# Receivers' edge sums taken from the dense columns, ahead of the scatter

### Which function is being tuned?

```python
msg_in = concatenate([edge_emb, node_emb[senders], node_emb[receivers]])
h = silu(msg_in @ W1_msg + b1_msg)
node_messages = segment_mean(h @ W2_msg + b2_msg, receivers)
new = silu(concatenate([node_emb, node_messages]) @ W1_upd + b1_upd) @ W2_upd + b2_upd
x = layernorm(x + new)
...
# second layer, edges in both directions and a loop per node
seg_sum = segment_sum(concatenate([x[node_i], stf]), node_i); cnt = segment_sum(1, node_i)
neighbors_sum = relu(segment_sum(concatenate([x[node_j], ef, et]) @ W1.T + b1, node_i))
out = concatenate([neighbors_sum, seg_sum / max(cnt, 1)]) @ W2.T + b2
x = layernorm(x + out)
```

### Which lines change?

The edge rows of a lot are summed by receiver straight from the dense columns in SBUF, with one-hots of the receivers made for a dense piece (up to eight columns) by VectorE; an edge that isn't placed has a zero key. The sum of a lot is taken in four pieces, added up in SBUF (`xwin`) and added to the DRAM table by a DMA of its own. The dealt tiles sum only h by receiver, in one PSUM bank for both lots of a body; the second copy of a self tile's edge rows has its own sum (`self_sum`). The row's last two columns are a count for either sum, and the two columns that are zero in the lower parts are left out of the matmuls. A chunk's buffer comes free after the senders' sum rather than after the receivers'.

```diff
+DENSE_TILES = (4, 32, 40, 52, 60, 72, 80, 92)
+DENSE_WINDOWS = (19, 5, 7, 9, 11, 13, 15, 17)
...
                 def load_chunk(i, c):
-                        hold(sp, dst_summed, s, i, c - RG + 1)
+                        hold(sp, trans, s, i, CH * (c - RG) + CH + SRC_LAG + 1)
...
+                def add_x(s, i, body, q, use, n):
+                    b = pool.value_load(base_i[0:1, bass.ds(i * (2 * U) + (2 + 2 * body + q), 1)], min_val=0, max_val=N - 1)
+                    hold(pool, sums_taken, s, i, use + 1)
+                    hold(pool, dwin_added, s, i, 16 * n)
+                    pool.dma_start(acc1_dram[bass.ds(b, P), 0:W], xwin[:, q, :], accum_op=ALU.add).then_inc(dwin_added.sem, 16)
...
+                def dense_sum(s, i, use, m, k):
+                    r = k % DP
+                    nj = PIECES[r][1]
+                    wait(pe, dense_ready, s, i, m + 1)
+                    wait(pe, mid_ready, s, i, 2 * m + 2)
+                    wait(pe, sums_taken, s, i, use - 1)
+                    for j in range(nj):
+                        for a in range(PARTS):
+                            n = edge_cols(a)
+                            last = pe.matmul(sbk[use % 2][:, 0:n], dense_oh[:, j, :], row_part(dense_b[:, r, j, :], a, n),
+                                             start=(j == 0 and a == 0), stop=(j == nj - 1 and a == PARTS - 1))
+                    last.then_inc(sums_ready.sem, 1)
+
+                def edge_cols(a):
+                    return W if a == 0 else W - 2
...
                     def dst_sum(i, t):
-                        for a in range(PARTS):
-                            pe.matmul(db[q][:, 0:W], rcv, edge_part(t, a), start=(b == 0 and a == 0),
-                                      stop=(b == SELF and a == PARTS - 1), skip_group_check=True)
                         for a in range(PARTS):
-                            last = pe.matmul(db[q][:, HB:WH], rcv, h_part(t, a), start=False,
+                            last = pe.matmul(hb[u % 2][:, q * D:(q + 1) * D], rcv, h_part(t, a), start=(b == 0 and q == 0 and a == 0),
                                              stop=(b == SELF and a == PARTS - 1), skip_group_check=True)
-                        if b == SELF:
-                            for a in range(PARTS):
-                                last = pe.matmul(db[q][:, 0:W], rcv, edge_part(t, a),
-                                                 start=False, stop=True, skip_group_check=True)
...
+                    def self_sum(i, t, last_pass):
+                        for a in range(PARTS):
+                            n = min(edge_cols(a), W - 1)
+                            last = pe.matmul(sbk[use % 2][:, q * W:q * W + n], oh[:, c % RO, 1, :, k], edge_part(t, a, n),
+                                             start=(a == 0), stop=(a == PARTS - 1))
...
                     def src_sum_tile(i, t, last_pass):
+                            for j in range(NP):
+                                if DENSE_TILES[j] == 2 * b and (not last_pass or ("dense", u, j) in LAST_USES):
+                                    dense_sum(s, i, use_no(("dense", u, j), last_pass), NP * u + LEAD + j, dense_event(u, j)[1])
                         for a in range(PARTS):
+                            n = edge_cols(a)
...
                 def deal_places(part, s, i, l, half, par, q):
+                    dve.tensor_tensor(dkeys[:, par, q, :, :], deal_in[:, half, q, 2, 0:T].unsqueeze(2).to_broadcast([P, T, 2]),
+                                      placed[:, :].unsqueeze(2).to_broadcast([P, T, 2]), ALU.mult)
...
+                def dense_onehots(s, i, body, k):
+                    dve.tensor_tensor(dense_oh[:, 0:nj, :].rearrange("p j (x d) -> p j x d", d=2),
+                                      dkeys[:, body % U, q, j0:j0 + nj, :].unsqueeze(2).to_broadcast([P, nj, P // 2, 2]),
+                                      iota_n[:, :].rearrange("p (x d) -> p x d", d=2).unsqueeze(1)
+                                      .to_broadcast([P, nj, P // 2, 2]), ALU.is_equal).then_inc(dense_ready.sem, 1)
+
+                def add_dense(s, i, use, body, k):
+                    q, r = k // DP, k % DP
+                    wait(dve, sums_ready, s, i, use + 1)
+                    if r > 0:
+                        dve.tensor_tensor(xwin[:, q, :], xwin[:, q, :], sbk[use % 2][:, 0:W], ALU.add).then_inc(sums_taken.sem, 1)
+                        return
+                    wait(dve, dwin_added, s, i, 16 * body if first else 16 * (4 * (body - 1) - 1 + 3 * q))
+                    dve.tensor_copy(xwin[:, q, :], sbk[use % 2][:, 0:W]).then_inc(sums_taken.sem, 1)
...
+                            if w_ in DENSE_WINDOWS:
+                                j = DENSE_WINDOWS.index(w_)
+                                v = u if j else u + 1
+                                if busy or ("dense", v, j) in LAST_USES:
+                                    dense_onehots(s, i, *dense_event(v, j))
```

More of the change, by code:

```diff
@@ L44 @@
 HB = W
-WH = W + D + 2
-HW = D + 2
+WH = W + D
 ROWW = W + W // 2 + 1
@@ L77 @@
 PREFIX_TILE = (16, 68)
+DENSE_TILES = (4, 32, 40, 52, 60, 72, 80, 92)
+DENSE_WINDOWS = (19, 5, 7, 9, 11, 13, 15, 17)
+NP = len(DENSE_TILES)
+LEAD = NP + DP - 1
 USES = []
@@ L81 @@
         USES += [("prefix", _u, q) for q in range(2) if PREFIX_TILE[q] == 4 * _g]
+        USES += [("dense", _u, j) for j in range(NP) if DENSE_TILES[j] == 4 * _g]
         USES.append(("group", _u, _g))
+    USES.append(("self", _u, 0))
 NU = len(USES)
+FIRST_USES = []
+for _n, _pieces in enumerate(((0, 1, 2, 3), (4, 5), (6, 7), (8, 9, 10))):
+    FIRST_USES += [("prefix", _n // 2, _n % 2)] + [("dense", 0, m) for m in _pieces]
+NF = len(FIRST_USES)
 FAR_ROW = P * TB + P * 2 * T
-LAST_USES = [use for use in USES if use[0] == "group"]
+LAST_USES = [use for use in USES if use[0] in ("group", "self") or use[0] == "dense" and use[1] == 0 and use[2] <= DP]
 FAR = 8192.0
@@ L88 @@
 assert NL % (2 * U) == 0 and NCH % RG == 0 and NCH % RO == 0 and NU % 2 == 0
+assert NP == 2 * DP and NF + len(LAST_USES) == NU
 PARTS = 3
@@ L102, in use_step @@
         return u * TB + min(4 * n + 3, 2 * NB - 1) + SRC_LAG
-    return u * TB + PREFIX_TILE[n] + SRC_LAG
+    if kind == "self":
+        return u * TB + 2 * SELF + 1 + SRC_LAG
+    return u * TB + (PREFIX_TILE if kind == "prefix" else DENSE_TILES)[n] + SRC_LAG
 class Count:
@@ L366, in gnn_kernel @@
         dst_summed = count("dst_summed", NCH, credit=NCH)
-        dwin_saved = count("dwin_saved", 2 * U, extra=2, credit=4)
-        dwin_added = count("dwin_added", 32 * U, extra=32, credit=16)
+        end_saved = count("end_saved", U, extra=1, credit=1)
+        dwin_added = count("dwin_added", 64 * U, extra=32, credit=16)
+        dense_ready = count("dense_ready", NP * U)
         xdw_ready = [[count(f"xdw_ready{u}{q}", 16) for q in range(2)] for u in range(U)]
         keys_saved = [count(f"keys_saved{u}", 16, credit=16) for u in range(U)]
-        window_done = count("window_done", U)
         tabs_loaded = count("tabs_loaded", 0, extra=32)
@@ L416, in gnn_kernel @@
             ahead = sb("ahead", [P, T, NT], BF16, c=c1)
-            same = sb("same", [P, T, T2], BF16, c=c1)
+            same = ahead[:, :, 0:T2]
             deal_in = sb("deal_in", [P, 2, 2, 3, T2], BF16, c=c1)
@@ L430, in gnn_kernel @@
             dwin = sb("dwin", [P, 2, WH], c=c1)
-            unread = sb("unread", [P, 2 * D3], BF16, c=c1)
+            xwin = sb("xwin", [P, 2, W], c=c1)
+            dense_oh = sb("dense_oh", [P, DJ, P], BF16, c=c1)
+            iota_n = sb("iota_n", [P, P], BF16, c=c1)
+            dkeys = sb("dkeys", [P, U, 2, T, 2], BF16, c=c1)
             minp = sb("minp", [P, NLX], c=c1)
@@ L465, in use_no, with dense_event @@
                 if last:
-                    return 4 + LAST_USES.index(use)
-                return 4 + u // U * NU + USES.index((kind, u % U, n))
+                    return NF + LAST_USES.index(use)
+                return NF + u // U * NU + USES.index((kind, u % U, n))
+            def dense_event(u, j):
+                m = NP * u + LEAD + j
+                return m // NP, m % NP
             def x_chunk(t):
@@ L487, in _ @@
                 end = sweeps(sp, "sweep_end_sp")
-                for cnt in (oh_ready, copied, h_raw, pre_done, sums_taken, dst_summed, dwin_saved, base_saved, *keys_saved):
+                for cnt in (oh_ready, copied, h_raw, pre_done, sums_taken, dst_summed, trans, end_saved, base_saved, *keys_saved):
                     sp.sem_inc(cnt.sem, cnt.credit)
@@ L497, in load_raw @@
                             hold(sp, scattered[r], s, i, n * 16 * nj)
+                            hold(sp, dense_ready, s, i, NP * body + k - 2)
                         lot = i * (2 * U) + n
@@ L585, in _, with add_end @@
                 end = sweeps(pool, "sweep_end_pool")
-                pool.memset(dense[:, :, :, W - 2:W - 1], 1.0).then_inc(s_set, 1)
```

(99 more changed lines are left out.)

60 lines of the change are left out of this document (31 added, 29 removed).

### What does the profiler show before the change?

The page is one execution under the profiler, slowest core; times in us unless marked ns, Lnnn a source line. Parts: engine busy times, 40 slices in busy tenths (PEclk is TensorE's granted clock), DMA queues, the critical chain, the costliest instruction groups (busy, mean ns, idle before and its releaser), DMA issues. The chain is left out here.

```text
span 5023.0 us, 200421 instructions
## 1 busy us (share of the span) xinstructions
PE 4326.4 (86%) x82170; PEld 4270.7 (85%) x82170; DVE 3398.9 (68%) x5321; ACT 2726.3 (54%) x4626; POOL 2013.5 (40%) x1804
## 2 busy tenths in 40 slices
PE   3069999999999999999999999999995499888875
PEld 3069999999999999999999999999994488888874
DVE  3657676767777676767676767767544577777765
ACT  0156555656656565656565656656551177666650
POOL 0475554545545555555454554545501200000001
PEclk9789999999999999999999999999995599999985
DMA  9487676767767777777676776777631100000012
GB/s 389 161 277 240 222 232 214 238 224 234 234 208 239 227 244 238 236 229 240 221 231 219 241 227 218 230 226 241 224 113 36 33 9 9 10 10 9 9 25 59
DMA packets 466904, 894.49 MB, mean 178 GB/s; under 512 B 111927, under 2 KB 344689, under 8 KB 463649
## 3 DMA queue, kind: packets, MB, share of 16 engines
q1 hardware_dynamic: 368033, 600.01, 38.9%
q0 software_dynamic: 92880, 250.27, 14.7%
q10 hardware_dynamic: 5104, 31.08, 1.5%
HBM read 575.17 MB, written 306.04 MB: 175 GB/s over the span
## 5 line engine op out<-in xcount | busy, mean ns | idle before, releaser
L618 POOL DMA_INDIRECT dealt_dram<-dense,idx x1612 | 1828.9, 1135 | 1594.1 <-issue 1346.0
L674 ACT ACTIVATE tcopy<-bank 128x512 bf16<-128x512 bf16 x2600 | 1541.5, 597 | 1319.1 <-PE bank L798 1294.0
L752 PE MATMUL bank<-xin,oh 128*128 128x194 bf16 x7800 | 1146.6, 255 | 19.9 <-issue 16.9
L777 PE MATMUL bank<-xin,oh 128*128 128x194 bf16 x7644 | 1104.9, 253 | 0.2 <-issue 0.2
L726 PE MATMUL bank<-wa_parts,tcopy 128*128 128x64 bf16 x15600 | 890.9, 194 | 6.8 <-issue 6.8
L795 PE MATMUL bank<-ident_b,oh 128*128 128x128 bf16 x5200 | 753.1, 227 | 165.8 <-ACT tcopy L674 70.2
L917 DVE TENSOR_TENSOR oh<-keys,iota_slot 128x1280 bf16<-128x1280 bf16 x520 | 498.0, 958 | 572.2 <-PE bank L755 566.4
L1730 ACT ACTIVATE n_adj<-bank 128x512 bf16<-128x512 f32 x1040 | 595.0, 597 | 284.6 <-PE bank L1746 284.5
L777 PEld LDWEIGHTS bank<-xin,oh 128*128 128x128 bf16 x7644 | 679.8, 118 | 1.3 <-issue 0.3
L752 PEld LDWEIGHTS bank<-xin,oh 128*128 128x128 bf16 x7800 | 643.8, 121 | 23.2 <-issue 19.6
L723 PE MATMUL bank<-xdw,tcopy 128*128 128x64 bf16 x7800 | 658.1, 194 | 5.1 <-issue 5.1
(11 more groups left out here) (233 smaller groups left out, 8374.5 us busy)
## 6 DMA issues: line engine op xcount, KB each, us to landing
xin<-dealt_dram SPq DMA_DIRECT2D x520, 730.0 KB
dense<-edges SPq DMA_DIRECT2D x153, 768.0 KB
dense<-edges SPq DMA_DIRECT2D x51, 672.0 KB
dealt_dram<-src_sum ACTq DMA_DIRECT2D x8, 3650.0 KB, 59.5
dealt_dram<-dense,idx POOLq DMA_INDIRECT x1612
acc_dram<-dwin POOLq DMA_DIRECT2D x54, 130.0 KB
acc_dram<-src_sum SPq DMA_DIRECT2D x5, 1300.0 KB, 53.0
xdw<-xd_dram SPq DMA_DIRECT2D x52, 96.0 KB
```

The lines of the kernel that those rows point to most:

```text
L618: pool.indirect_dma_start(out=dealt[body % U], in_=dense[:, r, j, :], in_offset=None, out_offset=bass.IndirectOffsetOnAxis(ap=idx[:, body ...
L674: act.activation(tcopy[:, t % RT, :], tb[t % 2][:, 0:2 * P].bitcast(BF16), ACT.Copy)\
L752: pe.matmul(db[q][:, 0:W], rcv, edge_part(t, a), start=(b == 0 and a == 0), stop=(b == SELF and a == PARTS - 1), skip_group_check=True)
L777: last = pe.matmul(sbk[use % 2][:, b % 2 * W:(b % 2 + 1) * W], oh[:, c % RO, 0, :, k], edge_part(t, a), start=(q == 0 and a == 0), stop=(q ...
```

### What were the times without the change?

| | before |
|---|---|
| median of three runs | 5014.72 us |
| profiled execution | 5024.71 us |
| its span | 5023.0 us |
| PE busy | 4326.4 us (86%) |
| DVE busy | 3398.9 us (68%) |
| ACT busy | 2726.3 us (54%) |
| POOL busy | 2013.5 us (40%) |
| L752, receivers' edge matmuls | x7800 |
| L777, senders' edge matmuls | x7644 |

### What was predicted before the run?

The prediction took TensorE to bound the sweep over dealt tiles and summed 5015 - 285 + 90 + 35 + 10 = 4865 us, lowered to 4840 us for overlapping waits, range 4740 to 4950 us.

### Did it help?

New time over old: 0.9783, so faster.

The changed kernel takes 4905.82 us (median of four runs, 4904.89 to 4907.47) against 5013.38 us of the kernel before: ratio 0.9783, 95% interval 0.9766 to 0.98, 107.6 us less. The forecast was 4840 us.

A forecast was written before the change was run, and what follows sets the result against it.

The forecast's parts named there:

- TensorE sets the pace, and some 285 us leave it.: Sweep over dealt tiles: TensorE busy 95%; 702 us of edge matmuls removed, 430 us dense sums added, about 12 us saved.
- ScalarE's split of 1.9 us is too long for TensorE's lead of two tiles; 0.5 us at each of 208 pieces, 90 us.: Sweep's dense pieces: three steps shrink from 3.69 to 2.88 us, too short for split, copy and signals; some 90 us return.
- VectorE's added work, busy 84%, 35 us of waits; the start 10 us longer.: Sweep: one-hots and 208 additions raise VectorE from 70% to about 84%, 35 us of TensorE waits; start grows about 10 us.
- The rival that would have made the kernel slower: Sweep: VectorE's late one-hots hold TensorE about 12 us in each of 26 bodies, over 300 us: 5060 us; slower 0.08.
- the sum of what comes back: Sweep and start: 90 us of ScalarE waits, 35 us of VectorE waits and 10 us of start, set against 285 us leaving.
- cut from 4865 to 4840 us: Whole kernel: part of the waits were said to overlap, so the summed 4865 us was lowered to 4840 us.

### Why was the prediction right in kind, and its gain too large?

The main cause: TensorE sets the pace of the sweep over the dealt tiles. Its work fell by 22.2 us in every pass (one turn of the sweep's loop, two bodies), 289 us over 13 passes. But 17.3 us more of stops came up in a pass, some 225 us over 13, so that a pass went from 271.1 to 266.2 us only. Of these 17.3 us, 5.1 are waits on ScalarE's copy of the transposes, 4.7 are stops for which the profile shows no reason ("issue"), and 1.7 are waits on VectorE. A lower clock behind the stops makes some 4.8 more, an estimate worked out below, and about 1 us stays unexplained.

That the shorter tile (0.96 us for 1.23) brings stops of itself is shown by taking most of the receivers' edge matmuls out of the kernel before with nothing added: 674 us of work went, the kernel got 467 us faster, and 207 us came back.

The other terms of the measured 107.6 us: the first and the last pass do better than the middle (252.7 for 263.7 us, and 214.5 for 249.4 us), since the first dense pieces (up to eight dense columns each) are summed before the sweep and the last body has none; and 24 us were won in a stage that was not changed.

- *"TensorE sets the pace, and some 285 us leave it."* Right. The tile's step fell by 0.27 us as read. A dense piece costs 2.04 us, or 1.78 us where it has seven columns, 411 us for all 208 (430 said); the net is 289 us.
- *"ScalarE's split of 1.9 us is too long for TensorE's lead of two tiles; 0.5 us at each of 208 pieces, 90 us."* Right in kind, too large (and 208 times 0.5 is 104). The trace has tile steps of 1.37 to 1.61 us for 0.96 us at five of the eight pieces of a body; with the split cut in two halves all five went and the kernel took 4857.5 us, 48 us less. Of the other three pieces one costs nothing, one is hidden behind a wait on VectorE, and one, which waits for the edges' keys, stopped TensorE before as well (in a pass 9.0 us, then 11.4).
- *"VectorE's added work, busy 84%, 35 us of waits; the start 10 us longer."* Near. Its busy share is 76% from 2000 to 3000 us; the forecast's own numbers give 81% once the stops that it adds are counted in the time. With nearly all of the added work cut the kernel took 4874.1 us, 32 us less. The start is 7 us longer, which is less than the traces of all kernels differ there. The rival that would have made the kernel slower, late one-hots that hold TensorE, needed 12 us in a body; TensorE's waits on VectorE are 26 us in the whole sweep. (Its 5060 us had also been added up without the 90 us of ScalarE's waits.)
- *The step that failed:* the sum of what comes back held ScalarE, VectorE and the start alone. It left out TensorE's "issue" stops, although the trace of the kernel before showed them (39.7 us at the transposes alone, 600 to 3000 us). They grew from 95.1 to 148.7 us in the sweep. With 64 idle matmuls put ahead of the loop the kernel took 4827.9 us, 78 us less, and the stops came to 88.5 us and lay at other tiles. So their size hangs on the place of the program in TensorE's stream. That they grew because the shorter tile uses the program up faster (46 instructions a microsecond for 41), as I had supposed, is not borne out: with the 64 matmuls in both kernels they come to 86.2 us without the change and 88.5 us with it. The stops at the turn of the sweep's loop do grow with the change at either place (53.5 to 71.7 us, and 60.2 to 72.4 us); those inside the loop grow at one place and shrink at the other (41 to 76 us, and 25 to 15 us). The sum was then cut from 4865 to 4840 us for waits that overlap, which went the wrong way.
- *Not forecast:* 24 us less behind the sweep. Before, TensorE stopped 12 times for 2.4 us at the turn of the second layer's loop; these stops are gone in the changed kernel, and also in the kernel before with 64 matmuls put ahead of its sweep (4988.5 us, 25 less). That loop's code is the same; its place in the program is not.

The forecast time was 66 us too low, and in part it was luck that it was not further off: without the 24 us that it did not foresee, the gain would have been some 84 us, half of the 175 forecast.

With the 64 matmuls in both kernels the change is worth 4988.5 - 4827.9 = 161 us, and a pass falls from 271.2 to 259.8 us, so that 11 us come back in it, near the 10 us a pass that 90 and 35 us of waits make over 13 passes. So of the 17.3 us given back in a pass some 6 hang on the place of the program. This doesn't show that 161 us are the worth of the change alone: it is its worth at one other place, and 107.6 us is what it is worth at the place that it has.

What the stops are can be told from where they lie. Counted in TensorE's instructions, weight loads and the sequencer's own included, all 560 stops without a shown reason inside the sweep's loop, in the traces of the kernel before, the changed one and the six made from them, lie multiples of 256 apart, to within one or two. The 64 matmuls, 128 instructions with their weight loads, move this grid by half of 256. Taking the receivers' edge matmuls out of the kernel before moves the second layer's loop by 2304 instructions, nine times 256, and leaves its twelve stops where they were (27.3 us). The page's row of the queue that moves instructions in the changed kernel:

```profile
q8 instruction: 702, 11.50, 1.0%
```

That is 11.50 MB / 702 = 16.4 KB a packet. The Trainium skill, "Runtime: NRT & Kernel Launch", section "Instruction fetch mechanics", says that an engine's instructions come in blocks of 16 KiB, 256 instructions, fetched while the block before is executed, which agrees with the packets and with the grid. It calls the cost of a block's end "mostly hidden"; in this trace it isn't, with 148.7 us of stops in the sweep, those at the loop's turn included, and the measurement decides. It also says that a taken branch can force a fetch; the turn of the sweep's loop, 5.3 to 7.1 us each time, is in line with that. That the stops are waits for the next block is still inferred, since the profile gives no reason for them. Only some points of the grid stop: a pass has about 40, of which eight do so in five passes of twelve or more. Which ones, and for how long, stays open. With TensorE's program unchanged and a chunk's buffer given back to the loads later, as in the kernel before, more of them stop (16.9 us in a pass for 13.2), so the loads have a part in it. Why a shift of 64 matmuls helps the changed kernel's sweep and not that of the kernel before stays open too.

A granted clock of half, the lower of the two levels (1.2 GHz), follows the longer stops, as here behind one of 3.81 us (timeline of PE, then the engine-busy view with the granted clock, 0.50, third from the end):

```profile
1167.44 0.41 PE L852 MATMUL bank<-ident_b,oh 128*128 128x128 bf16 x2 [3.81 <-ACT tcopy L703]
...
1167.30:1170.60 3.30, 3.16 (x22) 2.95 (x23) 0.00 (x0) 1.40 (x4) 0.43 (x1) 0.50 0.93 365
```

It holds for 20.5 us of a pass, for 11.0 before; at half speed the 9.5 us more would cost about 4.8 us, the estimate used above.

### What carries over to other kernels?

When the engine that sets the pace gets less work, list every wait of the tile's other engines against the new, shorter step before counting the gain: a piece of work on another engine that fitted into the lead (1.9 us in two tiles of 1.23 us) may not fit any more, and cutting it in two is cheap. Count the engine's own stops of no shown cause too, and look whether they come at the same instruction in every pass; if they do, put a few idle instructions ahead of the loop and time both kernels again before judging the change, since here that moved one kernel by 78 us and the other by 25. One such shift shows that the place matters, not what the change is worth without it.

### What was not expected of the hardware?

64 matmuls more made a kernel 78 us faster (4905.8 to 4827.9 us), and the same 64 put ahead of one loop took away 12 stops of 2.4 us at the turn of another loop, 3.7 ms later. TensorE's stops without a shown reason lay at fixed places of its program, at the same matmul in most passes and multiples of 256 instructions apart; some of these places stopped it regularly and most did not. A change of the program's length alone was worth 0.5 and 1.6% here.
